# First-layer tokens sorted by kept keys, maxima turned by transposes, and zero products in TensorE's first waits

## The chip, the cores and the metric

The kernel runs on one core of one Trainium2 chip. The metric is the device time of one execution in microseconds; before the change the runs took 1083.42 to 1085.30 us, with a median of 1085.19 (3 runs). The engines are TensorE (PE, with its weight loads as PEld), VectorE (DVE), ScalarE (ACT), GpSimd (POOL) and SyncE (SP), which issues the transfers.

## The reference

Sixteen sequences of 250 frames with 256 features go through two layers. The convolution over time gives 251 tokens. Cut to what the change touches, the first layer's attention is:

```python
mask = tril(ones((T, T))) * (arange(T) % 4 != 3)[None, :]
att = einsum('bhtd,bhsd->bhts', q, k) / sqrt(16)          # 16 heads of 16
att = softmax(where(mask == 0, -inf, att), axis=-1)
y = einsum('bhts,bhsd->bhtd', att, v)
```

So a query attends to the earlier tokens, and of every four keys the fourth is dropped. A feed-forward layer with values rounded to 8 bits follows. The second layer's attention works on distances (the softmax of minus the root of |q|² + |k|² - 2qk), and a mixture of eight experts with a capacity of 100 ends it.

## The kernel before

One sequence is a batch. Its work is cut into some 120 stages: `tok_s`, `tok_h` (convolution and projection), `f_*` (first attention), `ff_*` (feed-forward), `g_*` (second attention), `moe0`, `moe1`, `route`, `count` (experts). `PLAN` lists, for each engine, the stages in the order in which that engine takes them, each with a lag: in turn i the engine does the stage for batch i - lag. Lags go up to 3, so three turns fill the pipeline, a hardware loop does turns 3 to 15, and three turns drain it. Each engine runs its own list strictly in order; semaphores, one family per stage, are all that ties them together.

Results of TensorE go to three general banks in rotation (`gen`), to two pairs of banks for scores (`sco`), and one bank for values (`val`); a stage waits until the reader of the last user of its bank is done (`bank_free`).

The stages named later, with their lines:

- `f_q`, `f_k` (L772, fp32): the projections. ScalarE writes the high half-precision part (L629), VectorE the rest (L1117), and SP copies the parts into `f.Q` and `f.K`, which hold 96 rows per head plus a row for the maxima.
- `f_a0` to `f_a5` (L871, L872, L877, L878): the scores once, queries on the partitions, to find each query's maximum. `kept()` reads three of every four keys. A second product adds the causal mask through an identity (`identb`, `mask_q`). `f_a0` and `f_a3` hold the first 128 tokens of eight heads each, the other four the second part of four heads. VectorE reduces each (L1140, L1145) to `f.ext`.
- `f_m` (L900): the maxima are turned by an fp32 product with an identity, ScalarE scales them (L676), SP writes them as a row of `f.Q`. `g_near` does the same for the second layer.
- `f_b0` to `f_b7` (L910 to L913): the scores again, keys on the partitions, two heads a stage, with the mask added; ScalarE takes the exponential (L695). The dropped keys are pushed down by a row of large numbers (`lead`, `BIG`).
- `f_v0`, `f_v1` (L800): probabilities times values, four heads side by side in the array, 32 columns each.
- `f_t`, `f_u`, `g_t`, `g_u`, `f_t2`, `g_t2` (L781): transposes, copied out by ScalarE (L637). `f_w` (L763) is the value projection, `f_o` and `g_o` the output projections, whose sums and statistics VectorE takes (L1190, L1060, L1065).
- `g_a*` (L889, reduced by VectorE at L1153), `g_b*` (L930), `g_c*` (L919), `g_d*`, `g_e*`: the second layer's nearest distances, distances, shifts and exponentials.

Before the first batch SP loads the filter matrices, the weights and the first tokens; TensorE multiplies the two token matrices (L749), and the second load group of weights is issued behind the first `f_kl`.

Of the kernel before, what the change touches and what calls it, by code (L numbers as in the profile page):

```python
# [49 lines left out]
KEPT2 = (T + 1) // 4 * 3  # L50
# [3 lines left out]
BIG = 60000.0  # L54
# [19 lines left out]
    "gpsimd": [("g_p", 3), ("g_r", 3), ("f_r", 1)],  # L74
# [1213 lines left out]
```

## Time and profile before

| | |
|---|---|
| runs | 1083.42, 1085.19, 1085.30 us |
| profiled execution | 1082.43 us, of which the span is 1080.3 |
| mean granted clock over the span | 0.966 |
| TensorE busy | 974.1 us (90%) |
| VectorE, ScalarE busy | 762.1 us (71%), 715.9 us (66%) |
| chain that ended last | TensorE 75%, VectorE 12%, "issue" 5%, ScalarE 4%, transfers 2% |
| one turn of the loop | 60.12 us |

Products overlap in TensorE's pipeline, so the listed length of one is longer than the distance to the next; where it matters, distances between starts are read. The clock is given as a share of 2.4 GHz.

### The profile page before, as it was taken

What the parts mean: (1) busy time and instruction counts of PE and PEld (TensorE: products, weight loads), DVE (VectorE), ACT (ScalarE), POOL (GpSimd) and SP (SyncE); (2) the same over time, 40 slices, a digit from 0 to 9 for tenths busy, and PEclk for the clock granted to TensorE, in tenths of its full rate; (3) what the DMA queues carried; (4) which work ended last, traced back from release to release, by engine and by line L of the source; (5) the groups of instructions that cost most, each with busy time, mean ns of one, the idle gap of its engine ahead of it and who ended that gap; (6) DMA issues with size and microseconds to landing.
All of it is one profiled execution on the core that took longest, in us unless ns stands there. A gap on an engine that the chain in (4) does not pass through costs nothing.

```text
span 1080.3 us, 24483 instructions
## 1 busy us (share of the span) xinstructions
PE 974.1 (90%) x8540; PEld 780.0 (72%) x8540; DVE 762.1 (71%) x1697; ACT 715.9 (66%) x1201; POOL 85.1 (8%) x94
## 2 busy tenths in 40 slices
PE   4679899999999999999999999999999999987654
PEld 3457687777787787877787787877787877766422
DVE  5244767868686878868686878778686878766652
ACT  1043486777859586867869585867769595857570
POOL 3000100000101010000001010000001010100000
PEclk9699999999999999999999999999999999999975
DMA  3630402122212103022222113021222122020200
GB/s 85 178 56 8 62 4 47 35 30 48 31 36 41 31 19 58 21 30 48 30 44 34 29 33 45 19 40 39 30 48 31 34 39 35 11 32 10 31 11 10
DMA packets 45929, 40.67 MB, mean 38 GB/s; under 512 B 6674, under 2 KB 45644, under 8 KB 45900
## 3 DMA queue, kind: packets, MB, share of 16 engines
q1 hardware_dynamic: 45900, 40.30, 21.1%
q8 instruction: 17, 0.28, 0.1%
q14 instruction: 12, 0.10, 0.0%
HBM read 10.28 MB, written 4.11 MB: 13 GB/s over the span
## 4 chain that ended last, share of the span: by engine, by line
PE 75%; DVE 12%; issue 5%; ACT 4%; DMA 2%; SPq 1%; DVEq 0%; ACTq 0%
PE bank L763 11%; PE bank L968 10%; PE bank L772 10%; PE bank L800 9%; PE pair L889 4%; PE bank L781 4%; PE pair L930 3%; PE bank L978 3%; DVE g_ext L1153 3%; PE bank L986 3%; PE bank L945 3%; PE pair L877 2%; PE bank L919 2%; PE pair L910 2%; DMA xs<-in_x 2%
## 5 line engine op out<-in xcount | busy, mean ns | idle before, releaser
L1165 DVE SCALAR_TENSOR_TENSOR gpr<-gpr,bank 128x1004 f32<-128x1004 f32 x128 | 151.5, 1195 | 57.4 <-ACT gpr L714 46.2
L1153 DVE TENSOR_REDUCE g_ext<-pair 128x4 f32<-128x1004 f32 x128 | 149.5, 1190 | 5.5 <-PE pair L889 5.5
L717 ACT ACTIVATE gpr<-gpr 128x1004 f32<-128x1004 f32 x128 | 133.2, 1042 | 17.7 <-DVE gpr L1165 17.7
L711 ACT ACTIVATE gpr<-pair 128x1004 f32<-128x1004 f32 x128 | 128.8, 1006 | 20.7 <-PE pair L930 19.1
L714 ACT ACTIVATE gpr<-gpr 128x1004 f32<-128x1004 f32 x128 | 130.3, 1030 | 1.0
L968 PE MATMUL bank<-f_yt,w 128*128 128x251 f32 x512 | 123.1, 384 | 1.3 <-ACT f_yt L637 1.1
L695 ACT ACTIVATE fpr<-pair 128x748 f32<-128x748 f32 x128 | 99.1, 792 | 10.8 <-PE pair L913 10.2
L968 PEld LDWEIGHTS bank<-f_yt,w 128*128 128x128 f32 x512 | 93.3, 192 | 11.3 <-ACT f_yt L637 1.7
L889 PE MATMUL pair<-g_K,g_Q 128*128 128x251 f16 x512 | 71.8, 273 | 19.6 <-DVE g_ext L1153 16.3
L930 PE MATMUL pair<-g_Q,g_K 128*128 128x251 f16 x512 | 77.2, 274 | 6.4 <-ACT gpr L711 3.8
L733 ACT ACTIVATE h<-bank,col 128x251 fp8e4<-128x251 f32 x128 | 53.1, 467 | 34.2 <-PE bank L968 33.3
L1145 DVE TENSOR_REDUCE f_ext<-pair 128x4 f32<-128x756 f32 x64 | 60.4, 943 | 19.3 <-PE pair L878 17.9
L910 PE MATMUL pair<-f_Q,f_K 128*128 128x251 f16 x256 | 69.7, 272 | 1.7 <-ACT gpr L711 0.9
L889 PEld LDWEIGHTS pair<-g_K,g_Q 128*128 128x128 f16 x512 | 45.6, 98 | 34.0 <-DVE g_ext L1153 22.0
L800 PE MATMUL bank<-gpr,g_V 128*32 128x251 f32 (+1 forms) x1024 | 63.7, 390 | 6.8 <-ACT gpr L717 3.7
L930 PEld LDWEIGHTS pair<-g_Q,g_K 128*128 128x128 f16 x512 | 46.9, 98 | 27.3 <-ACT gpr L711 7.1
L599 POOL TENSOR_TENSOR g_hb<-g_h,row_go 128x512 f32<-128x512 f32 x16 | 20.4, 1275 | 533.0 <-DVE res L1238 533.0
L911 PE MATMUL pair<-mask_k,identb 128*128 128x128 bf16 x256 | 56.1, 219 | 0.0
L1140 DVE TENSOR_REDUCE f_ext<-pair 128x8 f32<-128x768 f32 x32 | 30.5, 953 | 36.1 <-PE pair L872 36.1
L919 PE MATMUL bank<-near,head_row 128*128 128x251 f16 x256 | 49.3, 277 | 7.3 <-DVE gpr L1165 6.8
L913 PE MATMUL pair<-mask_k,identb 128*128 128x123 bf16 x256 | 55.7, 218 | 0.0
L912 PE MATMUL pair<-f_Q,f_K 128*128 128x123 f16 x256 | 55.7, 218 | 0.0
(210 smaller groups left out, 2113.3 us busy)
## 6 DMA issues: line engine op xcount, KB each, us to landing
f_Q<-f_qh SPq DMA_DIRECT2D x32, 128.0 KB, 3.4
f_K<-f_kh SPq DMA_DIRECT2D x32, 128.0 KB, 3.8
g_Q<-g_qh SPq DMA_DIRECT2D x32, 128.0 KB, 3.5
g_K<-g_kh SPq DMA_DIRECT2D x32, 128.0 KB, 4.8
xs<-in_x SPq DMA_DIRECT2D x16, 128.0 KB
f_Q<-f_ql SPq DMA_DIRECT2D x16, 128.0 KB, 4.3
f_K<-f_kl SPq DMA_DIRECT2D x16, 128.0 KB, 4.5
g_Q<-g_ql SPq DMA_DIRECT2D x16, 128.0 KB, 5.4
```

Source lines behind the costliest of these rows:

```text
L695: ac.activation(fpr[:, slot:slot + 2, :], sco.bank(stage)[:, :, 0:T + T1], ACT.Exp, scale=HD ** -0.5).then_inc(sf.pr.sem, 1)
L711: ac.activation(slots, sco.bank(stage)[:, :, 0:2 * T], ACT.Ln).then_inc(g_log.sem, 1)
L714: ac.activation(slots, slots, ACT.Exp, scale=0.5).then_inc(g_dist.sem, 1)
L717: ac.activation(slots, slots, ACT.Exp, scale=-1.0).then_inc(sg.pr.sem, 1)
L763: mm = pe.matmul(dst[:, n * TP:(n + 1) * TP], lhs[:, m, n * P:(n + 1) * P], rhs[:, m, :], start=(m == 0), stop=(m == 1))
L772: mm = pe.matmul(dst[:, n * TP:n * TP + T], lhs[:, m, n * P:(n + 1) * P], rhs[:, m, 0:T], start=(m == 0), stop=(m == 1))
L800: mm = pe.matmul(*args, start=(m == 0), stop=(m == 1), tile_position=(0, 32 * c), skip_group_check=True)
L889: mm = pe.matmul(sco.bank(stage)[:, k, n * T:(n + 1) * T], g.Q[:, h, n * P:(n + 1) * P], g.K[:, h, 0:T], start=True, stop=True)
L930: mm = pe.matmul(sco.bank(stage)[:, n, k * T:(k + 1) * T], g.K[:, h, n * P:(n + 1) * P], g.Q[:, h, 0:T], start=True, stop=True)
L968: mm = pe.matmul(gen.bank(stage)[:, n * TP:n * TP + T], w1[:, m, (2 * k + n) * P:(2 * k + n + 1) * P], f.yt2[:, m, 0:T], start=(m == 0), s ...
L1153: ve.tensor_reduce(g.ext[:, :, 2 * n2:2 * n2 + 2].rearrange("p k j -> p j k"), sco.bank(stage)[:, :, 0:2 * T].rearrange("p h (k t) -> p h ...
L1165: ve.scalar_tensor_tensor(t, t, CLOSEST, shift[:, None, 0:2 * T].to_broadcast([P, 2, 2 * T]), ALU.max, ALU.subtract).then_inc(g_shift.sem, 1)
```

## The change

It has four parts.

1. The first layer's tokens are sorted within each block of 128 by their place in a group of four: all first ones, all second ones, all third ones, then the dropped ones. ScalarE's copy after `f_t` writes them in that order, its copy after `f_u` undoes it. Kept keys are then the first 96 of a block, contiguous; the dropped keys need no row of large numbers and take no part in `f_b`, whose weights and results have 96 instead of 128 columns and partitions, nor in `f_v`. The masks and the identity are sorted alike. The second block's last token stands at 125, so 254 and 126 columns are worked on where 251 and 123 were.
2. `f_m` and `g_near` turn the maxima by a transpose in place of a product.
3. TensorE multiplies a zeroed tile (128 x 512, bf16), 22 times before the first tokens, 15 after the first `tok_h`, 26 after the first `f_k`; the result is never read.
4. `PLAN` is a new table.

```diff
+BUSY = (22, 15, 26)
-KEPT2 = (T + 1) // 4 * 3
+TS1 = 126
+TS = P + TS1
...
-               ("ff_a3", 1), ("f_a5", 0)],
+    "tensor": [("g_c1", 3), ("f_a4", 1), ("ff_a3", 2), ("g_c2", 3), ("g_b4", 3), ("f_a5", 1), ("ff_b", 2),
+               ("f_m", 1), ("g_b5", 3), ("f_w", 1), ("tok_s", 0), ("f_b0", 1), ("f_b1", 1), ("g_c3", 3),
...
+                        ac.activation(f.yt[:].rearrange("p k (n c s) -> p (k n) s c", c=4, s=P // 4),
+                                      gen.bank(stage)[:, :].rearrange("p (k s c) -> p k s c", c=4, s=P // 4), ACT.Copy).then_inc(sf.yt.sem, 1)
...
+            def keep_busy(n):
+
+                for _ in range(n):
+                    pe.matmul(banks[3][:, :], spare[:, 0:P], spare[:, :], start=True, stop=True)
+
+            pe.wait_ge(spare_set, 1)
+            keep_busy(BUSY[0])
             pe.wait_ge(loaded_taps, 16 * N_TAPS)
...
-                            pe.matmul(o, f.Q[0:LEAD, h, 0:P], kept(f.K[0:LEAD, h, 0:P]), start=True, stop=False, skip_group_check=True)
-                            mm = pe.matmul(o, identb[:, :], mask_q[:, :], start=False, stop=True, skip_group_check=True)
+                            pe.matmul(o, f.Q[0:LEAD, h, 0:P], f.K[0:LEAD, h, 0:KEPT], start=True, stop=False, skip_group_check=True)
+                            mm = pe.matmul(o, sorted_ident[:, :], mask_q[:, :], start=False, stop=True, skip_group_check=True)
...
-                        mm = pe.matmul(gen.bank(stage)[0:NH, n * P:(n + 1) * P], src[:, n, :], ident[:, :], start=True, stop=True)
+                        mm = pe.transpose(gen.bank(stage)[0:NH, n * P:(n + 1) * P], src[:, n, :], ident[:, :])
...
-                        pe.matmul(o[:, 0:T], f.K[:, h, 0:P], f.Q[:, h, 0:T], start=True, stop=False, skip_group_check=True)
-                        pe.matmul(o[:, 0:P], identb[:, :], mask_k[:, :], start=False, stop=True, skip_group_check=True)
-                        pe.matmul(o[:, T:T + T1], f.K[:, h, P:TP], f.Q[:, h, P:T], start=True, stop=False, skip_group_check=True)
-                        mm = pe.matmul(o[:, T:T + T1], identb[:, :], mask_k[:, 0:T1], start=False, stop=True, skip_group_check=True)
+                        o = sco.bank(stage)[0:KEPT, k, :]
+                        pe.matmul(o[:, 0:TS], f.K[:, h, 0:KEPT], f.Q[:, h, 0:TS], start=True, stop=False, skip_group_check=True)
+                        pe.matmul(o[:, 0:P], sorted_ident[:, 0:KEPT], mask_k[:, :], start=False, stop=True, skip_group_check=True)
+                        pe.matmul(o[:, TS:TS + TS1], f.K[:, h, P:P + KEPT], f.Q[:, h, P:TS], start=True, stop=False, skip_group_check=True)
+                        mm = pe.matmul(o[:, TS:TS + TS1], sorted_ident[:, 0:KEPT], mask_k[:, 0:TS1], start=False, stop=True, skip_group_check=True)
...
+            ve.memset(spare[:], 0.0).then_inc(spare_set, 1)
```

TensorE's program from the first `tok_h` (`wc`) to the first product of `f_a0` (`f_K,f_Q`), before:

```order
L763 MATMUL bank<-wc,st_ 128x256 x4
L781 MATMUL bank<-ident,f_y 128x128 x4
L772 MATMUL bank<-f_yt,wf_q 128x251 x4
L772 MATMUL bank<-f_yt,wf_k 128x251 x4
L871 MATMUL pair<-f_K,f_Q 128x96
```

and now, `spare` being the zeroed tile:

```order
L782 MATMUL bank<-wc,st_ 128x256 x4
L757 MATMUL bank<-spare 128x512 x15
L800 MATMUL bank<-ident,f_y 128x128 x4
L791 MATMUL bank<-f_yt,wf_q 128x254 x4
L791 MATMUL bank<-f_yt,wf_k 128x254 x4
L757 MATMUL bank<-spare 128x512 x26
L897 MATMUL pair<-f_K,f_Q 128x96
```

The zero products stand behind `tok_h` and behind `f_k`; the rest of this piece keeps its order.

TensorE's program in the loop from `f_o` (`wf_o`) on, before; `g_Q,g_K` are the `g_b` stages, `g_K,g_Q` the `g_a` stages (`g_a6`, then `g_a7`), `g_y` is `g_t2`, `weg` is `moe0`:

```order
L763 MATMUL bank<-wf_o,f_ot 128x256 x4
L930 MATMUL pair<-g_Q,g_K 128x251 x4
L889 MATMUL pair<-g_K,g_Q 128x251 x4
L958 REGISTER_ALU
L781 MATMUL bank<-ident,g_y 128x128 x4
L930 MATMUL pair<-g_Q,g_K 128x251 x4
L811 REGISTER_ALU
L889 MATMUL pair<-g_K,g_Q 128x251 x4
L811 REGISTER_ALU
L986 MATMUL bank<-weg,g_yt 128x264 x2
```

and now:

```order
L782 MATMUL bank<-wf_o,f_ot 128x256 x4
L956 MATMUL pair<-g_Q,g_K 128x251 x4
L984 REGISTER_ALU
L800 MATMUL bank<-ident,g_y 128x128 x4
L915 MATMUL pair<-g_K,g_Q 128x251 x4
L830 REGISTER_ALU
L1012 MATMUL bank<-weg,g_yt 128x264 x2
L956 MATMUL pair<-g_Q,g_K 128x251 x4
L830 REGISTER_ALU
L915 MATMUL pair<-g_K,g_Q 128x251 x4
```

`g_t2` has moved ahead of `g_a6`, and `moe0` from behind `g_a7` to between `g_a6` and `g_a7`.

## Rows read from the trace of the kernel before

**Rows 1.** The page: span, and granted clock in 40 slices (tenths).

```profile
span 1080.3 us, 24483 instructions
...
PEclk9699999999999999999999999999999999999975
```

**Rows 2.** Busy time of each engine (instructions) in one loop turn, then clock and transfers.

```profile
280.73:340.85 60.12, 58.63 (x537) 47.65 (x541) 46.62 (x104) 44.49 (x76) 4.75 (x4) 1.00 0.21 35
```

**Rows 3.** TensorE's waits in the turn from 400.97: us in total, times, longest.

```profile
PE pair L889 <- DVE g_ext L1153: 0.9, 1, 0.9
...
PE bank L781 <- DVE g_y L1080: 0.2, 1, 0.2
```

**Rows 4.** Timeline of that turn: start, length, engine, operation, count [idle before].

```profile
414.22 0.76 DVE L1123 TENSOR_TENSOR g_V<-bank,row_gv 128x256 f32<-128x256 f32 x2 [0.46 <-ACT g_pv L701]
...
427.10 1.92 PE L763 MATMUL bank<-wf_o,f_ot 128*128 128x256 f32 x8
...
430.86 1.18 DVE L1153 TENSOR_REDUCE g_ext<-pair 128x4 f32<-128x1004 f32 x1
...
432.09 0.60 PE L889 MATMUL pair<-g_K,g_Q 128*128 128x251 f16 x4 [0.94 <-DVE g_ext L1153]
...
432.53 1.06 PE L986 MATMUL bank<-weg,g_yt 128*128 128x264 f32 x4
```

**Rows 5.** Timeline: products of `g_a`, then of `f_a0` and `f_a1`.

```profile
417.76 1.02 PE L889 MATMUL pair<-g_K,g_Q 128*128 128x251 f16 x8
...
437.50 0.22 PE L871 MATMUL pair<-f_K,f_Q 96*128 96x96 f16 x1
437.56 0.21 PE L872 MATMUL pair<-mask_q,identb 128*128 128x96 bf16 x1
437.61 0.22 PE L871 MATMUL pair<-f_K,f_Q 96*128 96x96 f16 x1
...
438.48 0.27 PE L877 MATMUL pair<-f_K,f_Q 96*128 96x189 f16 x1
...
438.63 0.27 PE L877 MATMUL pair<-f_K,f_Q 96*128 96x189 f16 x1
```

**Rows 6.** Timeline: transposes of `f_t2`, then `g_near` by products.

```profile
433.43 0.60 PE L781 MATMUL bank<-ident,f_y 128*128 128x128 f32 x4
...
437.80 0.61 PE L900 MATMUL bank<-ident,near 128*16 128x128 f32 x4
```

**Rows 7.** Weight loads from 280.73 to 340.85, by shape: count, busy us, mean ns, idle.

```profile
L910 PEld LDWEIGHTS pair<-f_Q,f_K 128*128 128x128 f16 x16 | 1.6, 98 | 0.5 <-ACT fpr L695 0.4
...
L763 PEld LDWEIGHTS bank<-wc,st_ 128*128 128x128 f32 x8 | 1.4, 190 | 0.2
...
L781 PEld LDWEIGHTS bank<-ident,f_y 128*128 128x128 f32 x8 | 0.9, 140 | 0.1
...
L900 PEld LDWEIGHTS bank<-ident,near 128*16 128x16 f32 x4 | 0.3, 96 | 0.1
```

**Rows 8.** Timeline of the first 54 us: TensorE.

```profile
10.53 0.87 PE L820 MATMUL bank<-toep,xs 128*128 128x160 f32 x2 [10.53 <-DMA xs<-in_x]
...
12.58 3.63 PE L749 MATMUL pair<-sq 128*128 128x256 f32 x8
...
23.00 1.07 PE L781 MATMUL bank<-ident,f_y 128*128 128x128 f32 x4 [3.97 <-DVE f_y L1080]
...
24.92 3.69 PE L772 MATMUL bank<-f_yt,wf_q 128*128 128x251 f32 x8 [0.84 <-ACT f_yt L637]
...
28.40 2.62 PE L772 MATMUL bank<-f_yt,wf_k 128*128 128x251 f32 x8
...
38.76 0.24 PE L871 MATMUL pair<-f_K,f_Q 96*128 96x96 f16 x1 [7.75 <-DMA f_K<-f_kl]
...
50.27 3.63 PE L763 MATMUL bank<-wf_v,f_yt 128*128 128x256 f32 x8
```

**Rows 9.** Stretch from 23.10 to 29.93: busy times, granted clock, transfers.

```profile
23.10:29.93 6.83, 5.99 (x16) 4.71 (x17) 0.23 (x1) 1.43 (x3) 0.00 (x0) 0.50 0.00 0
```

More of the change, by code:

```diff
@@ L73 @@
              ("f_q", 0), ("f_k", 0), ("f_ql", 0), ("f_kl", 0), ("out", 3)],
-    "gpsimd": [("g_p", 3), ("g_r", 3), ("f_r", 1)],
[6 rows of a table removed]
-               ("f_q", 0), ("f_u", 1), ("g_o", 3), ("f_k", 0), ("g_b0", 2), ("g_b1", 2), ("f_o", 1), ("g_t2", 3),
[8 rows of a table removed]
-               ("g_a4", 2), ("g_o", 3), ("f_q", 0), ("g_a5", 2), ("f_u", 1), ("f_k", 0), ("g_b0", 2), ("f_o", 1),
[5 rows of a table removed]
-               ("g_y", 2), ("f_w", 1), ("g_d4", 3), ("g_d5", 3), ("g_q", 2), ("g_k", 2), ("g_d6", 3),
-               ("tok_h", 0), ("g_d7", 3), ("g_sq", 2), ("f_y", 0), ("g_w", 2), ("g_n0", 3), ("g_a0", 2),
-               ("g_a1", 2), ("g_n1", 3), ("g_a2", 2), ("f_n0", 1), ("f_n1", 1), ("g_a3", 2), ("g_a4", 2),
-               ("g_o", 3), ("g_a5", 2), ("f_q", 0), ("g_z", 3), ("f_k", 0), ("f_o", 1), ("g_a6", 2), ("f_z", 1),
-               ("g_a7", 2), ("g_m", 2), ("moe0", 3), ("moe1", 3), ("route", 3), ("f_a0", 0), ("f_a1", 0),
-               ("count", 3), ("f_a2", 0), ("g_d0", 2), ("f_a3", 0)],
+    "gpsimd": [("g_p", 2), ("g_r", 2), ("f_r", 0)],
[6 rows of a table added]
+               ("g_v1", 3), ("f_b7", 1), ("f_t", 0), ("f_v1", 1), ("g_u", 3), ("f_q", 0), ("g_o", 3), ("f_u", 1),
[14 rows of a table added]
+               ("f_a5", 1), ("ff_b", 2), ("g_s", 2), ("f_w", 1), ("g_y", 2), ("g_d3", 3), ("g_d4", 3),
+               ("g_d5", 3), ("g_q", 2), ("g_k", 2), ("tok_h", 0), ("g_d6", 3), ("g_d7", 3), ("g_sq", 2),
[3 rows of a table added]
+               ("moe1", 3), ("g_m", 2), ("route", 3), ("f_a0", 0), ("count", 3)],
 }
@@ L282, in build @@
         NPF, NPG = 12, 12
-        fpr = sb("fpr", [P, NPF, T + T1])
+        fpr = sb("fpr", [KEPT, NPF, TS + TS1])
         gpr = sb("gpr", [P, NPG, 2 * T])
@@ L554, in settle @@
                 po.wait_ge(made, n)
-            for t in (zeros, ident, identb, mask_q, mask_k, heads_of, lead, epsc, near16, head_row):
+            for t in (zeros, ident, sorted_ident, mask_q, mask_k, heads_of, lead, epsc, near16, head_row):
                 step(po.memset(t[:], EPS if t is epsc else 0.0))
@@ L575, in _ @@
             step(po.memset(lead[0:1, 0, :], MSCALE))
-            step(po.memset(lead[0:1, 2, :], NSCALE))
-            step(po.memset(lead[0:1, 3, :], BIG))
-            step(po.memset(lead[0:1, 1, :].rearrange("o (s c) -> o s c", c=4)[:, :, 3], -BIG))
+            step(po.memset(lead[0:1, 1, :], NSCALE))
             settle()
@@ L648, in _ @@
                     await_read(ac, "f_w" if layer is f else "g_w", b)
-                    evict(stage, b, layer.yt, sig.yt)
+                    if layer is g:
+                        evict(stage, b, layer.yt, sig.yt)
+                    else:
+                        await_result(ac, stage, b)
+                        ac.activation(f.yt[:].rearrange("p k (n c s) -> p (k n) s c", c=4, s=P // 4),
+                                      gen.bank(stage)[:, :].rearrange("p (k s c) -> p k s c", c=4, s=P // 4), ACT.Copy).then_inc(sf.yt.sem, 1)
                 if stage == "f_q":
@@ L719, in _ @@
                     await_read(ac, "f_o" if layer is f else "g_o", b)
-                    evict(stage, b, layer.ot, sig.ot)
+                    if layer is g:
+                        evict(stage, b, layer.ot, sig.ot)
+                    else:
+                        await_result(ac, stage, b)
+                        ac.activation(f.ot[:].rearrange("p k (n s c) -> p (k n) c s", c=4, s=P // 4),
+                                      gen.bank(stage)[:, :].rearrange("p (k c s) -> p k c s", c=4, s=P // 4), ACT.Copy).then_inc(sf.ot.sem, 1)
                 if stage in ("f_o", "g_o"):
@@ L765, in project, with project_tokens @@
                 mm.then_inc(result(stage)[0].sem, 1)
-            def project_tokens(stage, lhs, rhs):
+            def project_tokens(stage, lhs, rhs, cols):
                 dst = gen.bank(stage)
@@ L804, in kept @@
             def kept(keys):
-                return keys.rearrange("p (s c) -> p s c", c=4)[:, :, 0:3]
+                return keys.rearrange("p (n t) -> p n t", n=2)[:, :, 0:KEPT]
             def bank_free(pool, turn, stage, it):
@@ L831, in _ @@
                     project(stage, st_, wc)
+                    if first(b):
+                        keep_busy(BUSY[1])
                 if stage in ("f_t", "g_t"):
@@ L842, in _ @@
                     bank_free(gen, turn, stage, it)
-                    project_tokens(stage, (wf if layer is f else wg)[stage[2]], layer.yt)
+                    if stage == "f_k" and first(b):
+                        busy_after = BUSY[2]
+                    else:
+                        busy_after = 0
+                    project_tokens(stage, (wf if layer is f else wg)[stage[2]], layer.yt, TS if layer is f else T)
+                    keep_busy(busy_after)
                 if stage in ("f_w", "g_w"):
```

54 lines of the change are left out of this document (27 added, 27 removed), and 39 rows, old and new, of the table PLAN.

## Prediction

> **What bounds the kernel now.** The page comes first: a span of 1080.3 us, and a clock row that shows full speed for all but the second slice and the last few [rows 1]. The view by stretches then cuts the middle into turns of the loop: one takes 60.12 us, and TensorE is busy for 58.63 of them at granted clock 1.00 (2.4 GHz), VectorE for 46.62, ScalarE for 44.49 [rows 2]. The loop has 13 turns (batches 3 to 15 enter in it), so 781.6 us are set by TensorE's stream, and about 300 us by the turns that fill and drain the pipeline. In the loop only two things shorten the time: fewer or quicker products, and fewer of TensorE's own waits. The view of waits names the largest of these, TensorE at L889 for VectorE's reduction at L1153, 0.9 us, and a smaller one at L781 for g_y, 0.2 us [rows 3].
>
> **The strided keys (L871, L877).** The maxima products read three of every four keys. In time order one pair of products (scores, then mask) starts every 0.11 us in f_a0, 437.50 to 437.61, though the mask's 96 contiguous columns need 0.05 of that; in f_a1 a pair takes 0.15 us, 438.48 to 438.63 [rows 5]. The eight products of 251 contiguous columns last 1.02 us from the first start to the last end, 0.107 us apart [rows 5]. By these two paces 96 contiguous columns cost 45 ns and 192 about 84 ns. A head goes from 0.11 + 0.15 = 0.26 us to 0.09 + 0.13 = 0.22. 16 heads: **-0.64 us** a batch.
>
> **The turned maxima (L900).** Four rows of fp32 products, 0.61 us, stand for two blocks; the transposes at L781 do four blocks in four rows and 0.60 us [rows 6]. As transposes the two blocks need two rows, 0.11 us less each. f_m and g_near: **-0.44 us** a batch.
>
> **The longer blocks.** 254 and 126 columns replace 251 and 123. f_b gains 9 columns a head (144 columns, 0.06 us), f_q and f_k 48 fp32 columns in two passes (0.04 us), f_v as much. **+0.14 us.** ScalarE's exponentials grow from 748 to 760 elements on idle time, and VectorE's f_a reductions from 756 to 768; both engines have 13 us of slack a turn [rows 2], so these cost nothing; without it they would cost 8 and 4 times about 12 ns. The two ScalarE copies f_t and f_u now write with a stride, of which no row has a price: between no change and double their 0.6 us, taken as no change, since f_q and f_o follow several products later. Two row loads and two fills less at the start are off the path.
>
> **The 96-column weights of f_b.** All 64 weight loads of f_b in a batch now have 96 half-precision columns, not 128, and the three short products of a head (128, 126 and 126 columns, 55 ns each by the pace above) must hide the load behind them. The rows: 128 half-precision columns are listed at 98 ns, 16 fp32 columns at 96, 128 fp32 columns at 190, and 128 fp32 columns that are transposed at 140 [rows 7]. So 112 more fp32 columns add 94 ns, 0.84 ns each, in products and 0.4 ns each in transposes, and the half-precision load streams at a tenth of a nanosecond per column. A 96-column half-precision load therefore streams in somewhere between 10 ns and 81 ns. I take the lower half, up to 0.4 x 96 = 40 ns, as in the rows where one pass reads the weights; that hides behind 55 ns. Cost nothing; the other end is a rival.
> The Trainium skill's page "TensorE: Matmul & The Clock Gate", section on weight-path perf modes, says that the fast load is used only for 128 weight columns that are not FP32, which speaks against this change. The rows agree as far as they go, and none has fewer half-precision columns; with the page's load time (columns over 1.2, an estimate of 80 ns here) the sum would lose the 1.1 us a batch worked out below.
>
> **The new order.** From the start of f_o's projection (427.10, 1.92 us) VectorE runs the sum and statistics and only then the reduction of g_a6 (430.86, 1.18 us), and g_a7 follows at 432.09 [rows 4]. In that time TensorE has only four products of 0.43 us each. Now moe0 (a row of 1.06 us, 0.9 of it issue) stands between g_a6 and g_a7, so 0.9 us of work moves into the wait. On its queue moe0 has g_b2 and g_a7 behind it; it waits for ScalarE's copy of g_t2, which now stands ahead of g_b1's logarithm. g_o now has 1.7 us of products ahead of it, not 0.9, behind g_u's copy, worth 0.2; g_c3 ahead of g_t takes most of the 0.2 at g_y [rows 3]. Against these 1.3 us I set 0.7 us: reductions now wait in other places (g_a3 for g_a1, f_a3 for f_a1 behind the routing's sums), each by 0.1 to 0.2 us when I follow the queues with these durations. **-0.6 us** a turn; ends: no gain, and -1.3.
>
> A loop turn is thus 60.12 - 0.64 - 0.44 + 0.14 - 0.6 = 58.6 us, 1.54 less; 13 turns: **-20 us**. In the turns outside, most of the same products wait for chains; 1 us more.
>
> **The start.** The first eight products of the filter take 3.63 us from 12.58; the projections f_q and f_k run from 24.92 to 31.02; f_w takes 3.63 from 50.27 [rows 8]. The clock in 23.10 to 29.93 is 0.50 (1.2 GHz), after a stretch in which TensorE waited 3.97 us for f_y [rows 8, 9]. In the loop eight fp32 products of that size take 1.92 us [rows 4]. With the clock held, the filter gains 1.7 us, f_q and f_k 2.6, and every step behind them moves along, the weight transfers too, since SP issues them behind f_kl. f_w now stands ahead of tok_s, which waited for its tokens, so its 3.6 us leave the path to f_b0, less what the wait then shows: 3 us. The f_a products, at half speed beside VectorE's reductions, give 0.7. **-8 us**; from -4 (the clock gains alone) to -10.
> What it adds: 22, 15 and 26 products of 512 columns, for which no row stands; twice the 251-column pace gives 0.22 us at full and 0.43 at half clock. 22 from about 2 us end at 7 to 11.4, against 10.53, where the tokens land; 15 take 3.3 to 6.4 in a wait of 3.97; 26 take 5.6 to 11.1 in one of 7.75 [rows 8]. At full clock all are covered; VectorE's filling of the tile delays its other fills by a quarter of a microsecond.
>
> **Sum.** The profiled execution took 1082.4 us (2.1 around its span), the median of the runs 1085.2, 2.8 more. 1082.4 - 20 - 1 - 8 = 1053; as a median of runs **1056 us**.
>
> **Rivals.** *The weights are not hidden.* At 0.84 ns a column and a start cost of 2 ns a load takes 83 ns: 28 ns show behind each of five short products of a two-head stage, 8 stages, 1.1 us a batch, 17.9 over 16 batches: 1074. For it: the slope in [rows 7]. Against: the transposes' loads. Chance 0.20.
> *VectorE becomes the chain, and the change is slower.* From g_V's sum at 414.22 to the end of g_a6's reduction at 432.04 VectorE has 17.8 us [rows 4], nearly without a pause, and the new order gives it the same steps in another sequence, with g_a0's reduction ahead of g_n0 and g_a5's behind g_z. If g_V starts late (its g_pv copy stands behind four exponentials on ScalarE) or a reduction stands behind a step not yet fed, all of it shows ahead of g_a7. From 2.2 us a turn on (29 us over 13) it eats the gain; at 2.6 the loop loses 1.05 a turn, 13.7, and with -9 outside the time is 1090. Against: 13 us of slack a turn. Chance 0.11.
> *The zero tile does not do what it is there for.* If the clock stays at 0.50 behind it, the three groups overrun by 0.9, 2.4 and 3.4 us while f_w's place still gives 1.7: the start is 5 us longer instead of 8 shorter: 1069. Chance 0.09.
>
> **How the numbers follow.** The forecast keeps 0.60; its own range is 1044 (start -10, loop -2.3 a turn) to 1069 (start -4, loop -0.93). The range that holds 8 in 10 takes in the weights rival up to a short start gain: 1043 to 1080. A measurement of this kernel tells 0.2% (2 us) from no change. All cases but VectorE's lie below 1083: faster 0.60 + 0.20 + 0.09 less 0.03 for their upper tails, 0.86; same 0.03; slower 0.11.
>
> **What would show it.** Turns of 58.6 us at clock 1.00; pairs of f_a 0.09 and 0.13 us apart; two rows a stage where L900 had four; f_b's products still 55 ns apart, with loads listed under 140 ns; the wait for the reduction ahead of g_a7 gone or under 0.3 us; clock 1.00 at f_q and f_k, and f_w over at about 43 us instead of 53.9 (50.27 + 3.63). Wrong: f_b's short products 80 ns apart with loads near 165 ns (first rival), VectorE's stretch over 20 us (second), clock 0.50 at f_q (third).

## The result, and the profile after

The changed kernel takes **1060.0 us** as a median of 4 runs (1056.6 to 1061.2), the kernel before 1084.3 beside it; the ratio is 0.9777, with a 95% interval from 0.9759 to 0.9795. That is faster by 24.3 us, inside the range of 1043 to 1080, and 4 us above the forecast of 1056. The total hides two errors of unlike size and opposite sign: in the profiled execution the loop gave 2.6 us more than forecast, and what lies outside it 10.6 us less.

The profiled execution took 1061.2 us. Its page first: the span, and the granted clock in 40 slices, to be held against [rows 1].

```profile
span 1059.3 us, 24503 instructions
...
PEclk8799999999999999999999999999999999998876
```

The span is 21.0 us shorter, yet there are more slices under 9, at both ends. The view by stretches cuts it in three where moe0 (the first experts' product of a batch) starts: for the first batch at 188.14 us where it was 192.04, for the thirteenth at 889.00 where it was 913.50. The first of them in the timelines, before and after:

```profile
192.04 1.06 PE L986 MATMUL bank<-weg,g_yt 128*128 128x264 f32 x4
```

```profile
188.14 1.15 PE L1012 MATMUL bank<-weg,g_yt 128*128 128x264 f32 x4 [0.39 <-ACT g_yt L636]
```

| stretch | before | after | difference |
|---|---|---|---|
| start to the first moe0 | 192.0 | 188.1 | -3.9 |
| twelve turns to the thirteenth moe0 | 721.5 | 700.9 | -20.6 |
| from there to the end | 166.8 | 170.3 | +3.5 |

One loop turn of the changed kernel (length, then busy time of TensorE, its loads, VectorE, ScalarE and GpSimd, clock, transfers), to be read against [rows 2]:

```profile
384.03:442.42 58.39, 57.49 (x531) 47.20 (x530) 46.62 (x105) 45.42 (x76) 4.75 (x5) 1.00 0.22 36
```

The turn lost 1.74 us, in TensorE's busy time 1.14 of them and 0.6 in its waits. VectorE is as busy as before; ScalarE is busy for 0.93 us longer, and nearly all of that is the two copies that sort the tokens and undo it. The copy after `f_u` in a turn before, then the copies after `f_u` (L731) and `f_t` (L653) now, from the lists of groups (mean ns behind the busy time):

```profile
L637 ACT ACTIVATE f_ot<-bank 128x512 f32<-128x512 f32 x1 | 0.6, 598 | 0.0
```

```profile
L731 ACT ACTIVATE f_ot<-bank 128x512 f32<-128x512 f32 x1 | 1.1, 1077 | 0.0
L653 ACT ACTIVATE f_yt<-bank 128x512 f32<-128x512 f32 x1 | 1.1, 1053 | 0.0
```

No wait of TensorE for these copies is listed in the turn. The view of TensorE's waits in the same turn, against [rows 3]:

```profile
PE bank L1012 <- ACT g_yt L636: 0.4, 1, 0.4
PE bank L1004 <- issue: 0.2, 1, 0.2
```

The 0.9 us ahead of `g_a7` are gone; `moe0` (L1012) now waits 0.4 us for ScalarE's copy of `g_t2`.

The timeline of TensorE shows the cheaper products: `f_a0` (L897, L898), `g_near` (L926) with `f_a1` behind it (L903, L904), and `f_b0` (L936 to L939), against [rows 5, 6]:

```profile
834.70 0.20 PE L897 MATMUL pair<-f_K,f_Q 96*128 96x96 f16 x1
834.74 0.21 PE L898 MATMUL pair<-mask_q,sorted_ident 128*128 128x96 bf16 x1
834.79 0.21 PE L897 MATMUL pair<-f_K,f_Q 96*128 96x96 f16 x1
...
837.31 0.38 PE L926 MATMUL bank<-ident,near 128*16 128x128 f32 x2
837.52 0.25 PE L903 MATMUL pair<-f_K,f_Q 96*128 96x192 f16 x1
837.61 0.21 PE L904 MATMUL pair<-mask_q,sorted_ident 128*128 128x96 bf16 x1
837.65 0.25 PE L903 MATMUL pair<-f_K,f_Q 96*128 96x192 f16 x1
...
852.07 0.27 PE L936 MATMUL pair<-f_Q,f_K 128*96 128x254 f16 x1
852.18 0.22 PE L937 MATMUL pair<-mask_k,sorted_ident 128*96 128x128 bf16 x1
852.24 0.22 PE L938 MATMUL pair<-f_Q,f_K 128*96 128x126 f16 x1
852.29 0.22 PE L939 MATMUL pair<-mask_k,sorted_ident 128*96 128x126 bf16 x1
852.35 0.27 PE L936 MATMUL pair<-f_Q,f_K 128*96 128x254 f16 x1
```

A pair of `f_a0` starts every 0.09 us (834.70 to 834.79), one of `f_a1` every 0.13, as forecast. The short products of `f_b` still start 0.055 apart: the 96-column weights are hidden.

The start, in the timeline of TensorE (start, length, line, count, idle before), against [rows 8]:

```profile
1.28 6.37 PE L757 MATMUL bank<-spare 128*128 128x512 bf16 x22 [1.28 <-DVE spare L1029]
10.08 0.51 PE L839 MATMUL bank<-toep,xs 128*128 128x160 f32 x2 [2.43 <-DMA xs<-in_x]
...
11.91 3.78 PE L768 MATMUL pair<-sq 128*128 128x256 f32 x8 [0.52 <-DMA row_bo<-in_b_bo]
...
25.31 1.95 PE L791 MATMUL bank<-f_yt,wf_q 128*128 128x254 f32 x8 [1.23 <-issue]
27.09 1.88 PE L791 MATMUL bank<-f_yt,wf_k 128*128 128x254 f32 x8
28.81 5.77 PE L757 MATMUL bank<-spare 128*128 128x512 bf16 x26
37.54 0.20 PE L897 MATMUL pair<-f_K,f_Q 96*128 96x96 f16 x1 [2.95 <-DMA f_K<-f_kl]
...
46.54 3.62 PE L782 MATMUL bank<-wf_v,f_yt 128*128 128x256 f32 x8
```

The projections run at full clock now (1.95 and 1.88 us). The filter does not (3.78 us for eight products), nor does `f_w` (3.62): the zero products ended 2.43 us before the tokens came and 2.95 before `f_k`'s rows (that this is why, the run with more of them tests). So `f_a0` starts only 1.2 us earlier than before, and `f_w` is over at 50.2 us, not at 43.

### The profile page after: what moved, and what is told of

The parts are those of the page before. It is cut to its first block, busy times and chain, and to the rows that moved or that the text cites. A ratio compares the mean times of both kernels' runs of the same rounds, so it can differ in the third digit from the quotient of the medians.

```text
span 1059.3 us, 24503 instructions
## 1 busy us (share of the span) xinstructions
PE 972.9 (92%) x8539; PEld 781.0 (74%) x8539; DVE 762.6 (72%) x1698; ACT 730.5 (69%) x1201; POOL 83.9 (8%) x92
## 4 chain that ended last, share of the span: by engine, by line
PE 59%; DVE 16%; ACT 12%; issue 8%; DMA 2%; SPq 1%; DVEq 0%; ACTq 0%
PE bank L994 11%; PE bank L782 8%; PE bank L819 7%; PE bank L791 4%; PE pair L915 4%; PE bank L800 3%; ACT gpr L723 3%; PE bank L1004 3%; DVE g_ext L1181 3%; PE bank L971 2%; ACT fpr L700 2%; PE pair L956 2%; PE pair L903 2%; PE pair L936 2%; ACT gpr L720 2%
## 5 line engine op out<-in xcount | busy, mean ns | idle before, releaser
L1181 DVE TENSOR_REDUCE g_ext<-pair 128x4 f32<-128x1004 f32 x128 | 152.8, 1195 | 13.1 <-PE pair L915 12.7
L700 ACT ACTIVATE fpr<-pair 96x760 f32<-96x760 f32 x128 | 99.1, 800 | 8.5 <-PE pair L939 7.5
L915 PE MATMUL pair<-g_K,g_Q 128*128 128x251 f16 x512 | 75.6, 274 | 11.5 <-DVE g_ext L1181 6.4
L936 PE MATMUL pair<-f_Q,f_K 128*96 128x254 f16 x256 | 71.1, 278 | 3.6 <-DMA f_Q<-nm 1.7
L1173 DVE TENSOR_REDUCE f_ext<-pair 128x4 f32<-128x768 f32 x64 | 59.7, 952 | 13.7 <-PE pair L904 13.7
L915 PEld LDWEIGHTS pair<-g_K,g_Q 128*128 128x128 f16 x512 | 47.4, 99 | 26.5 <-DVE g_ext L1181 15.0
L628 ACT ACTIVATE f_qh<-bank,col 128x254 f16<-128x254 f32 x32 | 13.4, 469 | 70.4 <-PE bank L791 70.4
L819 PEld LDWEIGHTS bank<-gpr,g_V 128*32 128x32 f32 (+1 forms) x1024 | 30.9, 111 | 36.7 <-issue 12.5
L937 PE MATMUL pair<-mask_k,sorted_ident 128*96 128x128 bf16 x256 | 56.0, 219 | 0.0
L939 PE MATMUL pair<-mask_k,sorted_ident 128*96 128x126 bf16 x256 | 55.8, 218 | 0.0
L938 PE MATMUL pair<-f_Q,f_K 128*96 128x126 f16 x256 | 55.8, 218 | 0.0
```

The costliest lines, as they stand in the source:

```text
L700: ac.activation(fpr[:, slot:slot + 2, :], sco.bank(stage)[0:KEPT, :, 0:TS + TS1], ACT.Exp, scale=HD ** -0.5).then_inc(sf.pr.sem, 1)
L819: mm = pe.matmul(*args, start=(m == 0), stop=(m == 1), tile_position=(0, 32 * c), skip_group_check=True)
L915: mm = pe.matmul(sco.bank(stage)[:, k, n * T:(n + 1) * T], g.Q[:, h, n * P:(n + 1) * P], g.K[:, h, 0:T], start=True, stop=True)
L936: pe.matmul(o[:, 0:TS], f.K[:, h, 0:KEPT], f.Q[:, h, 0:TS], start=True, stop=False, skip_group_check=True)
L1181: ve.tensor_reduce(g.ext[:, :, 2 * n2:2 * n2 + 2].rearrange("p k j -> p j k"), sco.bank(stage)[:, :, 0:2 * T].rearrange("p h (k t) -> p h ...
```

## The experiments

Two theories stood at the outset: that the zero products are worth little since the waits are filled only in part, and that the start is a chain of transfers and other engines which TensorE's clock hardly touches. For the loop, the question was which part gave the 1.74 us. Line numbers of the experiments' kernels differ a little from those above where lines were added. A ratio is always the time over that of the kernel before on the same chip; the experiments ran on four chips, so times are compared by ratios, and single profiles from different chips only with care.

**No zero products.**

```diff
-BUSY = (22, 15, 26)
+BUSY = (0, 0, 0)
```

> The changed kernel without any zero product (counts 0, 0, 0). In the changed kernel f_q and f_k of the first batch ran at clock 1.00 (1.95 and 1.88 us a row), yet the first f_a0 product started at 37.54 us, only 1.2 us before the 38.76 of the kernel before. Theory 1 (the zero products are worth what f_q and f_k gain): clock 0.50 at f_q and f_k again, f_k over 2.0 to 2.6 us later, first f_a0 product at 39.5 to 40 us, the loop's turn unchanged at 58.38 us, the whole about 2 us longer: 1062 us, ratio to the kernel before 0.9795. Theory 2 (the whole 8 us of the prediction's start was in the zero products): 1066 to 1068. Theory 3 (transfers set the start anyway): f_a0 still at 37.5 to 38, no difference within 1 us.

Measured: 1062.9 us, ratio 0.9798 (0.977 to 0.9826). That is 2 us above the changed kernel, as theory 1 has it, but with intervals that overlap; theory 2's 6 to 8 us are out. In the profile `f_q` takes 3.73 us again, `f_a0` starts at 38.18, 0.6 us later than with the products and not at theory 1's 39.5 to 40, although the first tokens came 0.7 us earlier; the first moe0 comes 4.5 us later, but the stretch behind the loop is 3 us shorter. The six runs spread from 1056.4 to 1065.5 us: what the products give is about as large as what changes from one execution to the next.

**More zero products at the start.**

```diff
-BUSY = (22, 15, 26)
+BUSY = (32, 17, 39)
+FILL = {(1, 'f_t'): 16}
```

> The changed kernel with more zero products: 32, 17 and 39 instead of 22, 15 and 26, and 16 ahead of the second batch's f_t, where TensorE waited 3.95 us. In the changed kernel the zero products ended 2.43 us before the first tokens and 2.95 us before f_a0, and the filter (3.78 us) and f_a1 to f_w (0.50 from about 40 to 52 us) ran at half clock. Theory 1 (the part of a wait that is left without products is what lets the clock fall): filter 2 us, f_w 1.9 us instead of 3.62, clock 1.00 from 10 to 72 us; 1.7 us for the filter, 1.7 for f_w, 1.5 for f_a, tok_s and f_b0, 1 to 2 for the second batch's f_q, f_k and f_a0: 4 to 6 us less, 1054 to 1056 us, ratio 0.973. Theory 2 (the fill is a chain of VectorE, ScalarE and transfers that TensorE's clock hardly touches): clock 1.00 but less than 1.5 us gained. Theory 3 (zero products do not hold the clock whatever their number): clock 0.50 in the same places.

Measured: 1055.6 us, ratio 0.9751 (0.9732 to 0.9771), 2.8 us below the changed kernel by the ratios, with intervals that overlap; in the profile the first moe0 comes at 184.1, 4.1 us earlier. By the middle values that is less than theory 1 asked and more than theory 2; the times alone don't part the two, but theory 3 is out by the clock. The expectation named the wrong stage: the 3.95 us are `f_t2`'s (it waits for `f_y` of the first batch's second normalization), so that wait was still empty here. The timeline of this kernel (L785 the filter, L808 `f_q`, L915 `f_a0`, L799 `f_w`, L817 the transposes):

```profile
12.04 1.99 PE L785 MATMUL pair<-sq 128*128 128x256 f32 x8
...
22.72 1.95 PE L808 MATMUL bank<-f_yt,wf_q 128*128 128x254 f32 x8 [1.23 <-issue]
...
34.95 0.20 PE L915 MATMUL pair<-f_K,f_Q 96*128 96x96 f16 x1
...
42.58 1.89 PE L799 MATMUL bank<-wf_v,f_yt 128*128 128x256 f32 x8
...
72.48 1.11 PE L817 MATMUL bank<-ident,f_y 128*128 128x128 f32 x4 [3.95 <-DVE f_y L1125]
```

Filter 1.99 us, `f_w` 1.89, and `f_w` over at 44.5, near the 43 that the prediction gave. Here the longest wait that is left without products in the first 50 us is 1.3 us, and filter, `f_q`, `f_k`, `f_a` and `f_w` all run at full clock; the wait ahead of 72.48, which is empty, leaves the transposes to start at half (1.11 us against 0.60 in [rows 6]).

**Zero products in the last three turns.**

```diff
+            def fill_wait(turn, stage, it):
+                n = FILL.get((turn, stage), 0)
...
             for turn, stage, b, it in turns(pe, "tensor"):
                 layer, sig = (f, sf) if stage[0] in "ft" else (g, sg)
+                fill_wait(turn, stage, it)
```

> The changed kernel with zero products also in TensorE's waits of the last three turns (6 to 30 each, 11 places, 132 in all, behind the wait for the bank they write). In the changed kernel the lead over the kernel before was 24.5 to 25.3 us at the last batches of the loop and 20.9 at the end, so the turns behind the loop are 4 us longer than they were, with granted clock 0.63 to 0.82 in stretches that had 1.00 before; the waits there add up to the same 41 us. Theory 1 (the clock does it): clock 1.00 to the end, moe of the last batch 4 to 8 us earlier, 1053 to 1056 us. Theory 2 (the new order's chain of VectorE and ScalarE does it): clock 1.00 and the end within 1.5 us of the changed kernel's. Theory 3 (the products overrun the waits): later than the changed kernel.

Measured: 1050.1 us, ratio 0.969 (0.9674 to 0.9707): 9.4 us below the changed kernel, with intervals that lie apart, and more than any theory gave. The view by stretches from the thirteenth moe0 to the end: first the kernel before, then the changed one, then this one.

```profile
913.50:1080.30 166.80, 119.15 (x926) 86.67 (x924) 97.75 (x222) 99.62 (x153) 9.49 (x8) 0.87 0.10 17
```

```profile
889.00:1059.30 170.30, 122.15 (x924) 89.47 (x924) 99.26 (x229) 100.61 (x155) 9.47 (x8) 0.85 0.10 18
```

```profile
887.65:1048.90 161.25, 136.38 (x1048) 93.94 (x1056) 99.14 (x229) 100.46 (x155) 9.46 (x8) 0.98 0.11 19
```

VectorE and ScalarE do the same work in all three; the clock goes from 0.85 to 0.98, and the stretch from 170.3 to 161.3 us. These turns, which by their waits look bound by the other engines, lose 9 us to TensorE's clock: each chain of theirs passes through a short stage of TensorE.

The start of this kernel is the same program as the changed kernel's, and ran otherwise (its first lines in the timeline):

```profile
1.28 7.22 PE L759 MATMUL bank<-spare 128*128 128x512 bf16 x22 [1.28 <-DVE spare L1047]
9.45 0.51 PE L857 MATMUL bank<-toep,xs 128*128 128x160 f32 x2 [0.95 <-DMA xs<-in_x]
...
12.03 1.99 PE L785 MATMUL pair<-sq 128*128 128x256 f32 x8 [1.35 <-DMA row_bo<-in_b_bo]
...
22.72 3.42 PE L808 MATMUL bank<-f_yt,wf_q 128*128 128x254 f32 x8 [1.23 <-issue]
```

Here the filter is quick and `f_q` slow; in the changed kernel's profile it was the other way round. For the filter that fits what was left of the waits ahead of it: 0.95 and 1.35 us here, 2.43 and 0.52 there. For `f_q` it doesn't: the waits ahead of it were 0.73 and 1.23 us in both. So the length of what is left does not decide alone, and these runs don't show what else does.

**The order of before in the changed kernel.**

```diff
 PLAN = {
-    "tensor": [("g_c1", 3), ("f_a4", 1), ("ff_a3", 2), ("g_c2", 3), ("g_b4", 3), ("f_a5", 1), ("ff_b", 2),
+    "tensor": [("g_b4", 3), ("g_c2", 3), ("ff_b", 2), ("f_m", 1), ("g_c3", 3), ("g_b5", 3), ("tok_s", 0),
...
```

> The changed kernel with the table of the kernel before as its order; sorted tokens, transposes and zero products stay. Theory 1 (the parts of the prediction's loop are right and the order is worth the rest, 1.74 - 0.94 = 0.80 us a turn): turn 60.12 - 0.64 - 0.44 + 0.14 = 59.18 us, g_a7 waits about 0.9 us for the reduction of g_a6 again, 13 turns give 10 us, and f_w stands behind tok_s again (up to 2 us): 1070 to 1072 us, ratio 0.988. Theory 2 (the order is worth nothing in the loop, the cheaper products are): 58.4 us a turn. Theory 3 (the order is worth more than that, because the shorter products leave VectorE's reductions behind): over 59.5 us a turn.

Measured: 1068.4 us, ratio 0.9873 (0.9846 to 0.99), turn 59.28 us: theory 1 by ratio and turn, with 0.90 us a turn for the order instead of 0.80; the median lies 1.6 us under what it gave. One turn in the view by stretches, and TensorE's largest wait in a turn:

```profile
423.53:482.81 59.28, 57.53 (x532) 47.59 (x530) 46.49 (x105) 45.56 (x76) 4.76 (x4) 1.00 0.21 36
```

```profile
PE pair L915 <- DVE g_ext L1181: 0.9, 1, 0.9
```

TensorE is busy for as long as in the new order (57.53 and 57.49): in the loop the order is worth waits and nothing else. The first moe0 came at 186.3 us here, no later than with the new order and the same zero products (186.9 to 188.1 in three profiles).

**Sorted tokens alone.** The edit is the two above together, and the maxima by products again:

```diff
-                        mm = pe.transpose(gen.bank(stage)[0:NH, n * P:(n + 1) * P], src[:, n, :], ident[:, :])
+                        mm = pe.matmul(gen.bank(stage)[0:NH, n * P:(n + 1) * P], src[:, n, :], ident[:, :], start=True, stop=True)
```

> Sorted tokens alone: the order of the kernel before, fp32 products for f_m and g_near, no zero products. Read by the loop's turn. The old order with sorted tokens and transposes had 59.28 us. Theory 1 (the transposes are worth the prediction's 0.44 us and the sorting 0.50, from 60.12): turn 59.62 to 59.72 us, and the whole at 1075 to 1078 us. Theory 2 (the transposes' gain is lost in a wait that follows, the gain in the old order is the sorting's): turn 59.3. Theory 3 (sorting gives nothing beyond its longer blocks): turn 60.1.

Measured in a single execution: the turn is 59.74 us, 0.38 less than before, of which TensorE's busy time explains more than all:

```profile
401.50:461.24 59.74, 58.12 (x538) 47.74 (x534) 46.61 (x104) 45.45 (x76) 4.75 (x4) 1.00 0.21 36
```

58.12 against 58.63 in [rows 2] is 0.51 of busy time, as forecast (0.50), and 0.13 of it comes back as waiting. The transposes then take the turn to 59.28, 0.46 less, and the busy time to 57.53, 0.59 less. Theory 1 holds. The whole took 1081.1 us, over the expected 1078, with a start and an end as they fall in a single execution.

**f_b's weights 128 columns wide.**

```diff
-                        o = sco.bank(stage)[0:KEPT, k, :]
-                        pe.matmul(o[:, 0:TS], f.K[:, h, 0:KEPT], f.Q[:, h, 0:TS], start=True, stop=False, skip_group_check=True)
+                        o = sco.bank(stage)[:, k, :]
+                        pe.matmul(o[:, 0:TS], f.K[:, h, 0:P], f.Q[:, h, 0:TS], start=True, stop=False, skip_group_check=True)
...
```

> The changed kernel with f_b's weights 128 columns wide again (keys and sorted identity whole, results on 128 partitions, of which 96 are read). In the changed kernel f_b's loads are listed at 123 ns against 98 for 128 columns, its three short products start 55 ns apart, and the first gap of some stages is 150 instead of 110 ns. Theory 1 (the 96-column loads are slower but hidden behind 55 ns): loads at 98 ns, products 55 ns apart as before, the 150 gaps back at 110, which are 2 to 4 a batch: turn 58.2 to 58.4 us, the time within 3 us of the changed kernel's. Theory 2 (the loads cost TensorE time in each product): turn under 57.5 us and 12 us less in all.

Measured: ratio 0.9777 (0.9755 to 0.9798), that of the changed kernel; turn 58.33 us, 0.05 less. The list of weight loads in the changed kernel, then in this one (mean ns behind the busy time):

```profile
L937 PEld LDWEIGHTS pair<-mask_k,sorted_ident 128*96 128x96 bf16 x16 | 2.0, 123 | 0.0
```

```profile
L937 PEld LDWEIGHTS pair<-mask_k,sorted_ident 128*128 128x128 bf16 x17 | 1.7, 98 | 0.0
```

A load of 96 columns is listed 25 ns longer than one of 128, and that is all but free behind 55-ns products. Theory 1 holds.

**A load that nothing hides.**

```diff
-            keep_busy(BUSY[0])
+            keep_busy(30)
+            for cols in (96, 128, 64, 32):
+                for _ in range(16):
+                    pe.matmul(banks[3][0:cols, 0:24], spare[:, 0:cols], spare[:, 0:24], start=True, stop=True)
```

> The changed kernel with 30 zero products at the start and behind them four groups of 16 products of 24 columns, whose weights have 96, 128, 64 and 32 bf16 columns: the distance of two starts is then what a load costs that nothing hides. Rows so far: 128 half-precision columns listed at 98 ns, 96 at 123, and f_b's products 55 ns apart hide the latter. Theory 1 (0.4 ns a column, as the fp32 transposes' loads, for 96 columns, and the quick load for 128): 40 to 55 ns at 96, less at 128. Theory 2 (0.84 ns a column): 80 ns at 96, 54 at 64, 27 at 32, and 128 columns quicker than 96. Theory 3 (by the columns alone, 128 the slowest). The whole about 3 us longer than the changed kernel for the probe itself.

Measured, the distances of starts in the trace (the first one or two of a group differ):

```
weights 128 x 96    45 ns
weights 128 x 128   25 ns
weights 128 x 64    32 ns
weights 128 x 32    25 ns
first product behind a change of width: 96 to 128: 45, 128 to 64: 103, 64 to 32: 109
```

The whole took 1061.2 us in its single execution. 96 columns cost 45 ns: theory 1, near the 40 that the prediction took between 10 and 81. The Trainium skill ("TensorE: Matmul & The Clock Gate", sections on loading the stationary operand and on the weight-path perf modes) says that a load of fewer than 128 half-precision columns is not the fast one, and gives columns over 1.2, an estimate of 80 ns here. The first holds, 45 against 25; the second does not, the load takes about half of that.

**Both sets of zero products together.** The counts at the start (27, 17, 39), 17 ahead of `f_t2`, and the last turns' with two places enlarged and one added.

> Both sets of zero products in one kernel: 27, 17 and 39 at the start, 17 ahead of the first batch's f_t2 (the wait of 3.95 us that the run with the longer start meant and missed: it had put them ahead of f_t), and those of the last three turns, with 12 instead of 6 ahead of g_v0, 12 instead of 10 ahead of g_b5 and 5 more ahead of g_u of the turn before the last. Theory 1 (each stretch is worth what it gave alone, since the loop between them is bound by TensorE at full clock): 2.8 us from the start by the ratios, 9 from the last turns, 1 to 2 from the f_t2 wait: 1046 to 1049 us, ratio 0.966, clock 1.00 in all 40 slices but one or two. Theory 2 (the start's gain is spent in the pipeline's fill): no better than the 1050 of the last turns alone.

Measured: **1043.9 us**, ratio 0.9651 (0.9633 to 0.9669), 13.7 us below the changed kernel by the ratios; the best version here. The sum is theory 1's, its two terms are not so plain: in this profile (of the slowest of the five runs) the start gives 9.2 us to the first moe0 and the stretch behind the loop 6.3, 164.0 us instead of 170.3.

```profile
span 1043.8 us, 24855 instructions
...
PEclk9999999999999999999999999999999999999997
```

```profile
879.82:1043.80 163.98, 140.28 (x1060) 95.59 (x1069) 99.25 (x229) 100.44 (x155) 9.47 (x8) 0.97 0.11 18
```

The first moe0 starts at 178.9 us, 13.1 before that of the kernel before. The five runs lie within 2.5 us. By the ratios it is 4.2 us faster than the run with the last turns alone filled, with intervals that lie apart, so filling the start pays too.

**Zero products in the kernel before, nothing else changed.**

```diff
+BUSY = (27, 17, 39)
+FILL = {(1, 'f_t2'): 17, (16, 'g_a7'): 7, (17, 'g_t'): 18, (17, 'g_sq'): 8, (17, 'g_b1'): 9, (18, 'g_c3'): 14, (18, 'g_v0'): 12, (18, 'g_v1'): 10, (18, 'g_t2'): 17, (18, 'count'): 7}
```

> The kernel before with nothing changed but zero products: 27, 17 and 39 at the start, 17 ahead of the first f_t2, and 7 to 18 each in eight waits of the last three turns. Theory 1 (the waits' clock is worth the same whatever the rest of the kernel does; the change with all waits filled is 13.6 us below the changed kernel, and the changed kernel's own products gave some 2): turn 60.12 us as before, clock 1.00 in nearly all slices, 12 to 15 us less: 1066 to 1070, ratio 0.986 to 0.989. Theory 2 (the gain of the last turns needs the new order, whose chain leaves TensorE last): the start's 5 to 7 us alone, 1075 to 1078.

Measured: 1071.9 us, ratio 0.9899 (0.9871 to 0.9926), 11 us less, between the theories. The first moe0 comes 7.2 us earlier; the stretch from the thirteenth moe0 on takes

```profile
906.51:1070.80 164.29, 134.04 (x1021) 92.18 (x1026) 97.67 (x222) 99.24 (x153) 9.48 (x8) 0.96 0.10 17
```

instead of 166.80. That is 2.5 us less, with 102 products in nine places; in the new order it was 9.0 (132 in eleven) and 6.3 (both sets together). The places differ: here waits of 3.54 and 2.98 us are left without products, in the other two the longest are 2.0 and 1.8. And so do single profiles: without products there, this stretch takes 166.9 to 170.3 us in six profiles of the new order, and 166.6 to 171.0 in five of the old one (in two of these moe0 is moved as below). The three filled ones end close together: 164.3, 161.3 and 164.0. That the new order gains more there than the old one is not shown.

**Only moe0 moved.** The old order with the move on which the prediction's term for the order rested.

```diff
-("g_a6", 2), ("g_t2", 3), ("g_b2", 2), ("g_a7", 2), ("moe0", 3),
+("g_t2", 3), ("g_a6", 2), ("moe0", 3), ("g_b2", 2), ("g_a7", 2),
...
-("g_b0", 2), ("g_b1", 2), ("f_o", 1), ("g_t2", 3),
+("g_b0", 2), ("g_t2", 3), ("g_b1", 2), ("f_o", 1),
```

> The changed kernel with the order of the kernel before, in which only g_t2 and moe0 are moved as the change moves them: TensorE takes g_t2, g_a6, moe0, g_b2, g_a7, and ScalarE's copy of g_t2 stands ahead of g_b1's logarithm. Read by the loop's turn: the old order has 59.28 us, the new one 58.38. Theory 1 (the prediction's step: 0.9 us of moe0's work moves into the wait for g_a6's reduction, less what then waits elsewhere): 58.5 to 58.8 us, the wait ahead of g_a7 under 0.3. Theory 2 (the gain is the whole table's, with VectorE's reductions earlier; moe0's move only exchanges the wait for another, of moe0 for g_t2's copy): 59.0 to 59.3 us.

**And moe1 ahead of f_t2.**

```diff
-("f_t2", 1), ("moe1", 3),
+("moe1", 3), ("f_t2", 1),
```

> The old order with g_t2 and moe0 moved (turn 59.32 us, no better than the 59.28 without the move: the wait ahead of g_a7 went, but f_t2 now waited 0.7 us for VectorE's f_y and moe0 0.4 for g_t2's copy), and now also moe1 ahead of f_t2, as in the new order. Theory 1 (the moved work only pays where the next stage that VectorE feeds is covered too): the wait of f_t2 goes, turn 58.6 to 58.8 us. Theory 2 (what limits the turn there is VectorE's chain from f_o to g_a7's reduction, so the wait moves on again, to g_b3, ff_a0 or f_a0): 59.2 to 59.4 us. The whole is not read from it: one look, with the start and the end as they fall.

Measured, in a single execution each: turns of 59.32 and 59.31 us; the old order had 59.28. A turn of the first, then of the second:

```profile
426.58:485.90 59.32, 57.67 (x529) 47.58 (x530) 46.54 (x105) 45.56 (x76) 4.75 (x4) 1.00 0.21 36
```

```profile
423.57:482.88 59.31, 57.70 (x529) 47.58 (x530) 46.53 (x105) 45.56 (x76) 4.75 (x4) 1.00 0.22 36
```

TensorE's largest waits in a turn, in the first and in the second:

```profile
PE bank L800 <- DVE f_y L1107: 0.7, 1, 0.7
PE bank L1012 <- ACT g_yt L636: 0.4, 1, 0.4
```

```profile
PE bank L994 <- DVE lg L1232: 0.6, 1, 0.6
PE bank L1012 <- ACT g_yt L636: 0.4, 1, 0.4
```

Theory 2 holds both times. The wait ahead of `g_a7` went, and came back in front of the transposes of `f_t2`; with these covered, in front of `ff_a0`, whose bank VectorE had not read. In the new order `f_a0` stands between `g_b3` and `ff_a0`; that this covers the last one is argued, the move was not tried alone.

**The changed kernel once more.**

> The changed kernel itself once more, on the same chip as these. Theory 1 (when the clock rises behind the first zero products and falls behind the waits differs from execution to execution, and with it the start and the end, not the loop): turn 58.38 us, another place of the half clock at filter, f_q, f_a and in the last turns, the first moe0 up to 4 us from the 188.1 us of the first profile, ratio 0.976 to 0.979. Theory 2 (the start is the same each time): first moe0 within 0.3 us of 188.1.

Measured: ratio 0.9768 (0.9737 to 0.9799), turn 58.39 us, first moe0 at 187.7, the stretch behind the loop 169.0 at clock 0.84. The first moe0 differs by 0.4 us only, near theory 2's 0.3 and far from theory 1's 4; and filter and projections stand where they stood in the first profile. But the run with the last turns filled, whose start is the same program, had them the other way round, with the first moe0 at 186.9, which is what theory 1 meant. What the start takes does change from one execution to the next, by 1.2 us in these three.

## Why the prediction was right or wrong

**The loop: right in mechanism, too small in size.** Forecast 1.54 us a turn, measured 1.74, 13% more, taken apart by the orders and products above:

| term a turn | forecast | turn | TensorE busy |
|---|---|---|---|
| sorted tokens (0.64 less 0.14) | -0.50 | -0.38 | -0.51 |
| transposed maxima | -0.44 | -0.46 | -0.59 |
| order | -0.60 | -0.90 | -0.04 |

The sum by TensorE's paces met the busy time of the sorted tokens to 0.01 us, partly by luck: its +0.14 counts 48 added columns for `f_q` and `f_k`, which have 24 (four products of three columns each), a few hundredths too much. In the old order 0.13 us of the gain went into waits. It is not the waits for VectorE and ScalarE at `g_a7` and `g_b`, which are listed as before (0.9 and 0.2); a wait of 0.2 at `ff_b` (L1004) is new in the list, and no releaser is shown for it. The copies with a stride, which the prediction put between no change and double and took at no change, came out near the upper end, 0.93 us of ScalarE a turn for the two; ScalarE has 13 us idle in a turn, and no wait for them is listed.

**The order: the right sign for an incomplete reason.** The step said that "0.9 us of work moves into the wait" with `moe0`, less 0.7 for waits in other places. The two runs with the move alone show that it gives nothing: the wait goes down TensorE's queue to the next stage that VectorE feeds, 0.9, then 0.7, then 0.6 us. The 0.90 are those of the whole table; which of its other moves they need was not taken apart. The rival by which VectorE's chain would make the change slower did not come: from g_V's sum to the end of g_a6's reduction it takes 17.9 us, as the 17.8 of [rows 4].

```profile
405.65 0.76 DVE L1151 TENSOR_TENSOR g_V<-bank,row_gv 128x256 f32<-128x256 f32 x2 [1.20 <-ACT g_pv L707]
...
422.37 1.18 DVE L1181 TENSOR_REDUCE g_ext<-pair 128x4 f32<-128x1004 f32 x1
```

**The weights: right.** The rival with 83 ns a load is out; 45 ns bare, 0.05 us a turn in all.

**The start: the step that failed.** It read "With the clock held, the filter gains 1.7 us, f_q and f_k 2.6, and every step behind them moves along", and gave -8. Measured to the first moe0: -3.9 in the profile; and some 2 us of the whole for the zero products. Without them the first moe0 comes 0.6 us later than before (192.7), so the other large term, 3 us for `f_w`'s place, does not show there: `f_w` is over 3.7 us earlier in the changed kernel, yet the order of before, with the same zero products, reaches its first moe0 no later (186.3). These are single profiles, which differ by about a microsecond. The price per product was right, the premise was not: the prediction worked out when the products would end (7 to 11.4 us for the first group, 26 ending up to 2 us before the wait did) and asked only whether they overran, not whether the rest of the wait would cost the clock. The run with longer groups gets the filter, `f_q`, `f_k`, `f_a` and `f_w` at full clock together, and its first moe0 is 8.0 us earlier than before; with `f_t2`'s wait filled as well, the first moe0 is 13.1 us earlier than before.

**The turns behind the loop: no gain.** "1 us more" of gain was forecast; the stretch behind the loop is 3.5 us longer (2.2 in the second profile), at clock 0.85 and 0.84 where it was 0.87. With the clock held it is 161.3 or 164.0. Without, the profiles of one order differ by as much as these 3.5 us (166.9 to 170.3 in the new one), so the sign is not shown either. What is shown is that the clock costs this stretch of the new order up to 9 us while VectorE and ScalarE do the same work.

In the terms of the sum, which was made for the profiled execution: 13 turns gave 22.6 us instead of 20, and what lies outside them cost 1.6 (22.6 less the span's 21.0) instead of gaining 9. The span is 21 us shorter, not 29. By the medians the change gave 24.3, so 1.7 lie outside the loop. That the median is only 4 us from the forecast, where the profiled execution is 8, is luck: the sum added 2.8 us to get from the profiled execution to the median, and this time the profiled one was the slowest of its four runs, 1.2 above it.

## What to carry to other kernels

Look at the granted clock outside the steady loop, wait by wait. Products of a zeroed tile in TensorE's waits gave 11 us to the old kernel and 13.7 more to the changed one, the latter in a kernel whose longest waits without products are 1.4 us ahead of the loop and 1.8 us behind it; also in turns that seem to belong to the other engines. And when work is moved into a wait, follow the queue to the next stages that the late engine feeds: unless they are covered too, the wait only moves.

## What was not expected of the hardware

- The same program ran the filter at full clock in one execution and at half in two others. Of the zero products at the very start, the first 7, 11 and 14 came some 427 ns apart, before the distance fell to 216 ns, in three profiles (the changed kernel, the last turns filled, the longer start). The Trainium skill ("TensorE: Matmul & The Clock Gate", on the clock gate) says that the number of slow first products differs from run to run; these rows agree.
- Where the weights' width falls from 128 to 64 columns or from 64 to 32, the first product starts 103 and 109 ns after the one before; from 96 to 128 there is no such gap (45 ns).
- Products at half clock in the last turns, where TensorE is busy for 72% of the time, cost some 9 us of 170: 9.4 by the ratios, in the run that filled these waits and changed nothing else.
- ScalarE's copy of 512 columns took 0.60 us, and 1.05 to 1.08 where it writes them in another order with a stride.
